# A transformer tower on one core: unread bf16 products on TensorE around the coupling layers and attention 3

### What does this kernel compute?

```python
def coupling(out):                      # layer 2, feed-forward
    gf = global_net(out.mean(axis=1))
    for _ in range(3):
        tf = sigmoid(gelu(gelu(gelu(out @ w1 + b1) @ w2 + b2) @ w3 + b3) @ w4 + b4)
        c = 0.1 + adaptive_range * (0.7 * gf + 0.3 * tf - 0.5) * 2.0
        out = out + c * twist(out)
    return out
def attention3(x):                      # gated linear attention, 4 heads
    gk = log_sigmoid(x @ Wgk1 @ Wgk2 + bgk2) / 16
    o = scan(x @ Wq / 8, x @ Wk, x @ Wv, gk)   # S = S * exp(gk) + k v ; o = q S
    g = x @ Wg
    return (o * rsqrt(mean(o * o) + eps) * w * silu(g)) @ Wo
h = layernorm(h + coupling(h))
h = layernorm(h + attention3(h))
h = layernorm(h + last_ffn(h))          # five dense layers with gates
```

### Which lines change?

Seven calls that issue 43 of the 46 unread products are taken out (one stands in a loop): five in each of the coupling cycles 1 and 2, six and five around the norm behind them, three and six in attention 3, three between the statistics of the norm behind attention 3 and ten after it. The three inside the norm before attention 3 stay. The helper `warm` itself is unchanged, and so is the bank that it writes.

```diff
                 for cyc in range(1, CYCLES):
-                    warm(5)
                     second(cyc, 0)
...
                 rotate([b for b in range(8) if b not in spare])
-                warm(6)
                 norm_half(5, "z_ffn2", between=3)
-                warm(5)
...
                 for f in HALVES:
-                    warm(3 * f)
                     pe.wait_ge(S["o3_sq"], f + 1)
...
-                warm(6)
                 for f in HALVES:
                     pe.wait_ge(S["o3_out"], f + 1)
...
-                norm_half(6, "z_attn3", between=3)
-                warm(10)
+                norm_half(6, "z_attn3")
                 rotate(range(8))
```

### What did one profiled run look like?

How to read it: one execution, slowest core, us unless ns; L and a number is a source line. 1 busy time by engine, 2 the same in 40 slices (tenths; PEclk the granted TensorE clock), 3 DMA queues, 4 the chain that set the end, 5 groups by cost and what they waited for, 6 DMA issues and landing times.

```text
span 583.3 us, 7573 instructions
## 1 busy us (share of the span) xinstructions
PE 516.8 (89%) x2890; PEld 402.7 (69%) x2890; DVE 366.5 (63%) x654; ACT 258.7 (44%) x459; POOL 138.4 (24%) x93
## 2 busy tenths in 40 slices
PE   4999997898879695799998879999787989999996
PEld 2666543765435353799998868686754876999995
DVE  1376779455886965586684563977355664755553
ACT  2442422137998550265543332443344624644421
POOL 0370000001585693066670005500000040000000
PEclk9999999899998997799999998999988998999999
DMA  9930000025000008900004000000493000000000
GB/s 302 314 136 0 1 2 0 1 81 244 1 0 1 1 0 344 431 9 1 0 2 146 1 0 1 1 2 1 151 436 145 1 0 2 1 1 0 1 1 22
DMA packets 5682, 40.59 MB, mean 70 GB/s; under 512 B 596, under 2 KB 1632, under 8 KB 4368
## 3 DMA queue, kind: packets, MB, share of 16 engines
q1 hardware_dynamic: 5648, 40.13, 17.6%
HBM read 39.80 MB, written 0.33 MB: 69 GB/s over the span
## 4 chain that ended last, share of the span: by engine, by line
PE 68%; DVE 19%; ACT 5%; issue 4%; POOL 3%; DMA 0%; POOLq 0%; DVEq 0%; ACTq 0%
PE bank L543 20%; PE bank L572 8%; PE bank L574 8%; PE bank L573 8%; PE bank L834 5%; DVE SCR L1393 2%; PE bank L600 2%; PE bank L651 2%; PE bank L661 1%; DVE PAT L1685 1%; DVE SCR L1671 1%; PE bank L724 1%; POOL SCR L2677 1%; PE bank L1136 1%; PE bank L1115 1%
## 5 line engine op out<-in xcount | busy, mean ns | idle before, releaser
L2696 POOL TENSOR_TENSOR BIG_R<-BIG,WTOK_R 128x768 fp32r<-128x768 f32 x24 | 46.6, 1957 | 42.5 <-ACT WTOK_R L2279 42.5
L543 PE MATMUL bank<-H,PAT 128*128 128x160 f32 (+1 forms) x256 | 37.5, 303 | 2.5 <-issue 1.2
L572 PE MATMUL bank<-PAT_R,BIG_R 128*128 128x320 f32 x128 | 39.6, 309 | 0.0
L543 PEld LDWEIGHTS bank<-H,PAT 128*128 128x128 f32 (+1 forms) x256 | 34.6, 187 | 5.6 <-issue 3.5
L2179 ACT ACTIVATE SQ<-ZX 128x320 f32<-128x320 f32 x16 | 7.5, 469 | 59.3 <-DVE ZX L1431 59.1
L572 PE MATMUL bank<-WTOK_R,BIG_R 128*128 128x320 f32 x96 | 31.7, 330 | 0.4 <-DVE SCR L1743 0.4
L543 PE MATMUL bank<-WTOK,BIG 128*128 128x512 f32 x72 | 31.1, 592 | 0.0
L1671 DVE TENSOR_TENSOR SCR<-SCR,bank 128x1280 f32<-128x1280 f32 x18 | 26.0, 1483 | 7.8 <-PE bank L817 7.8
L574 PE MATMUL bank<-WTOK_R 128*128 128x320 f32 x96 | 30.8, 321 | 0.0
L573 PE MATMUL bank<-WTOK_R 128*128 128x320 f32 x96 | 30.8, 321 | 0.0
L2331 ACT ACTIVATE SCR<-PAT 128x640 f32<-128x640 f32 x36 | 26.8, 825 | 8.0 <-PE bank L834 8.0
(11 more groups left out here) (415 smaller groups left out, 1395.6 us busy)
## 6 DMA issues: line engine op xcount, KB each, us to landing
BIG<-in_w_exp SPq DMA_DIRECT2D x2, 4608.0 KB, 13.4
BIG<-in_w_fh SPq DMA_DIRECT2D x2, 4096.0 KB, 22.6
PAT<-in_patches SPq DMA_DIRECT2D x16, 256.0 KB
PAT<-in_w_l SPq DMA_DIRECT2D x1, 4096.0 KB, 15.2
WTOK<-in_w_tok SPq DMA_DIRECT2D x1, 2304.0 KB, 15.1
PAT<-in_w_l SPq DMA_DIRECT2D x1, 2192.0 KB, 8.7
WMAM<-in_w_mam SPq DMA_DIRECT2D x1, 2048.0 KB, 18.0
WTOK<-in_w_f SPq DMA_DIRECT2D x1, 2048.0 KB, 7.8
```

The source lines that it names most:

```text
L543: ins = pe.matmul(out, w[:, k, m0:m1], x[:, k] if xs is None else xs(k), start=(k == 0), stop=(k == tiles - 1))
L572: pe.matmul(out, wl, x, start=(first and k == 0), stop=False)
L2696: pool.tensor_tensor(BIG_R[:, c], BIG[:, c], exact(exp_hi[e % 2][:, at:at + PART]), ALU.subtract).then_inc(*did("w_lo"))
```

### How fast was the old version?

| what | before |
|---|---|
| median of three runs | 586.06 us |
| profiled execution, its own time | 585.21 us |
| profiled execution, span | 583.3 us |
| mean granted TensorE clock, share of full speed | 0.966 |
| TensorE busy (products) | 516.8 us, 89% |
| VectorE busy | 366.5 us, 63% |
| ScalarE busy | 258.7 us, 44% |
| GpSimd busy | 138.4 us, 24% |
| chain of work that ended last | TensorE 68%, VectorE 19%, ScalarE 5%, issue 4% |
| the unread products, `warm` | 46, from 428.5 us on; 0.380 us median of one record |

### Faster or slower?

New time over old: 1.0136, so slower.

The changed kernel took 594.45 us, the median of 17 runs (590.55 to 597.55), against 587.40 us for the kernel before beside it (17 runs, 581.57 to 590.22). The ratio is 1.0136, 95% interval 1.0106 to 1.0166: slower by 8 us (7 us between the medians), where 2 us had been forecast. A second measurement, beside other runs of the kernel before, gave 595.06 against 589.57 us, ratio 1.0122 (1.0064 to 1.0180). The medians here are over all runs, while the ratios leave out runs over 1.5% above the fastest of the same kernel, and a ratio differs from the quotient of two medians by up to 0.003.

What follows compares the result with a forecast made beforehand. The prediction took TensorE (busy 89% of the span) to bound the kernel, in short pieces with a varying clock where the change acts. It summed -4.2 + 6 = +2 us to about 588 us, range 581.5 to 594 us.

Steps and rivals of the forecast that it cites:

- The mechanism: Around the removed products: they delay products behind them and fill gaps; without them thin stretches get thinner and TensorE's clock falls.
- four places: Cycles, first products of attention 3, its output product, start of last layer: a half-clock stretch each, losing about 1.5 us.
- -4.2 us of delay: Three groups on the chain of waits: next product's data is there 1.2, 1.6 and 1.4 us before the group ends.
- +6 us of lost clock: Four places from the cycles to the last layer: half-clock stretches lose about 1.5 us each, together 6 us.
- four stretches of about 3 us at half clock: Cycles, attention 3's first products, its output product, last layer's start: four more or longer half-clock stretches, about 3 us each.
- Half the length: At all four places: each half-clock stretch of about 3 us loses half its length, about 1.5 us.
- three groups on the chain of waits: Groups ending at 436.93, 451.57 and 485.22 us: removing them gains 1.2, 1.6 and 1.4 us.
- the third group: Norm behind the cycles: data there at 450.00 us, group ends at 451.57 us, so 1.6 us gained.
- The ten ahead of the last layer: Before the last layer: followed by 0.79 us of idle time, in a wait that ends later anyway; no gain counted.
- the 594 us: Start of the last layer: a longer clock fall there would give 594 us instead of about 588 us.
- the chance of 0.57: Whole kernel: time within 1% of before 0.57; faster by over 1% 0.15, slower by over 1% 0.28.

### Why was the prediction wrong?

The main cause of the measured outcome: without the unread products TensorE runs longer at half clock, 1.2 GHz, above all in the coupling cycles. There the granted clock is 0.50 for about 20 us in one piece, and the stage from the last product of cycle 0 to the norm behind the cycles grows from 15.47 to 17.41 us (in both profiles taken of the changed kernel, called first and second below). The other traces agree: this stage took 14.14 to 15.47 us in the three with its unread products at full width (512 columns), and 17.27 to 17.43 us in the four without them. The falls at the start of the last layer cost another 1.6 to 2.6 us (87.41 us before, 88.96 and 90.02 us after), those at the output product 1.5 to 2.7 us. With the sixteen products of the cycles (five, five and six) and the ten ahead of the last layer in place and the other seventeen gone, the kernel took 588.01 us, ratio 0.9990 (0.9947 to 1.0032): with those twenty-six no loss can be seen. Against 1.0136 and 1.0122 for the change, the ratio was 1.0029 (0.9991 to 1.0067) with the sixteen alone put back, 1.0070 (1.0034 to 1.0106) with the ten alone, and 1.0092 (1.0060 to 1.0124) with the seventeen alone. The three shares add up to more than the whole; the intervals are wide enough for that, and no run tells whether they overlap.

**The mechanism** in the prediction was right: the products fill gaps, without them TensorE spends more time at half clock, and this outweighs the delay that they cause. By the granted clocks between 428 and 510 us it fell three times before, for 10 us together; it also fell three times after, for 31 us in the first profile and 38 us in the second. The falls became longer, not more. The prediction named four places: the clock was then at half in the cycles, at the output product and at the last layer, and at the first products of attention 3 in one profile of two only (25.91 us after 25.45; 25.46 in the other). That it is the streaming, and not the instructions in the queue, is shown for the cycles by one trace with all 46 kept at 8 columns: 17.41 us at a clock of 0.57, the same as with none. (The runs of that kernel, in two groups around 590 and 597 us, do not settle it.) The Trainium skill, page "TensorE: Matmul & The Clock Gate", section "Part 1: The HAM clock gate", states that "the default state is throttled, and activity releases the throttle" and that the hardware does not count instructions. The traces agree with the second, with the numbers just given. What the clock is by default they do not show: the first 10 us of the kernel before, with 2.00 us of work for TensorE, stand at 1.00.

**What failed, stage by stage.** The forecast was -4.2 us of delay and +6 us of lost clock. Set beside the seven stages that both traces were cut into, from the last product of cycle 0 on (us against the kernel before):

| stage | forecast | first profile | second profile |
|---|---|---|---|
| coupling cycles 1 and 2 | -1.2 + 1.5 | +1.94 | +1.94 |
| norm behind them | -1.6 | -0.43 | -0.02 |
| attention 3, up to the statistics of its heads | +1.5 | +0.01 | +0.46 |
| these statistics | -1.4 | -1.08 | -1.08 |
| output product | +1.5 | +1.50 | +2.71 |
| next norm | 0 | 0.00 | -0.01 |
| last layer | +1.5 | +1.55 | +2.61 |
| together | +1.8 | +3.5 | +6.6 |

Two steps failed: the fall in the cycles, put at about 3 us of half clock (it was 20 us in the first profile and 24 us in the second), and the delays counted as gained in the cycles and in the norm behind them, 2.8 us, of which the norm gave back 0.02 to 0.43 us. The second profile, whose sum is near the 7 us between the medians, adds longer falls at the two dense places.

**The loss was mis-sized.** The prediction took four stretches of about 3 us at half clock, 12 us in all; it was 20 to 27 us more. The stretches were read off the kernel before, in which unread products stood behind each thin place. Without them, nothing in the cycles brought the clock back: a cycle has work for TensorE in groups of 0.8 to 1.4 us, some of them back to back, with waits of 0.5 to 1.3 us for activations and vector work between. So the first fall lasted until the norm behind the cycles, in the second profile until the first products of attention 3. By the mean clock of the stage, 11.6 us more of the cycles were at half clock (0.43 x 2 x 17.41 - 0.11 x 2 x 15.47). At the dense places one fall cost up to 2.7 us, since it can cover most of a stage.

**Half the length was right only in dense stages.** In the last layer TensorE is the limit (busy 83.53 of 88.96 us), and a fall costs a little under half its length (3.4 us of products at half clock cost 1.55 us, 5.7 us cost 2.61 us). In the cycles the activations and the vector work run on as before, and only the products on the chain grow (four products of a cycle from 0.81 to 1.45 us); 11.6 us more at half clock cost 1.94 us net.

**The gain was over-read.** The prediction took 4.2 us of delay off three groups on the chain of waits, as if their length were their own. It compared six products that took 2.56 us with five that took 1.83 us, but those five ran at a clock of 0.59 themselves; at full clock five take 1.19 us. Two of the delays were there because the group ran at half clock in that execution: five products took 2.25 us and six took 2.56 us. In a trace where the five of a cycle ran at full clock they took 1.19 us and ended 0.02 us after the data of the next product was there; in one where the statistics ran at full clock, that stage took 6.97 us with the products and 6.98 us without. So at full clock these two groups cost next to nothing: in the cycles there was nothing to gain then, and the 1.1 us gained in the statistics is what the fall of that one execution had cost there.

For the third group, the five behind the norm that follows the cycles, that norm got no shorter in one profile (7.94 us after 7.96) and 0.43 us shorter in the other: the 1.6 us went to products at half clock. Among these are the three unread products that the change leaves in the norm. They stand on its chain of waits, where the records of two took 1.06 us (452.17 us in the first profile); with all products 8 columns wide the norm took 6.92 us, at the same clock of 0.50 as the 7.94 us. How much of the 1.6 us can be had depends on the clock: with the sixteen of the cycles in place and the five out, the norm took 6.60 us in one trace and 7.56 us in another.

**The ten ahead of the last layer** were rightly put off the chain (they delay nothing: the norm in which they stand takes 6.40 us with them and without). That they keep the clock for the last layer was right too: put back alone, they returned it to 87.40 us.

**The range** of 581.5 to 594 us missed the 594.45 us by little, and the direction was forecast, but as too small to call: the chance of 0.57 stood on a change within 1%. That its upper end came so near is luck: the 594 us stood for a longer fall at the last layer, and that fall cost 1.6 to 2.6 us; the long one was in the cycles.

### What carries over to other kernels?

Judge filler products by the state of the clock at the dense work behind them and not by their own place on the chain of waits: a delay read from one execution may be there only because that execution was at half clock. When they are taken out, expect that a stage of small dependent products may stay at half clock until denser work comes, as here, and price it by the products on its chain (here from 0.81 to 1.45 us each group), and a dense stage by half the length of the fall. Fillers are needed where they stop a long fall in a thin stage or keep the clock for a dense one; here 26 of the 43 did all of that within the noise of the runs (ratio 0.9990, up to 1.0032).

### What did the runs show of the hardware that was not expected?

- In the first profile of the changed kernel the granted clock stayed at 0.50 from 434 to 452 us, while TensorE was never idle for more than 1.3 us and had work for 0.76 to 2.00 us of every 2 us.
- The scatter between executions of one kernel goes with the clock. Of 31 runs of the kernel before, the fastest took 583.72 us at a mean granted clock of 0.974 and the slowest 591.18 us at 0.955. A straight line through all 31 has 3.3 us for each 0.01 and leaves about a tenth of the variance. A single profile can therefore be several microseconds off in stages that no edit touched; the profiled executions of two other kernels, the same up to the end of cycle 0, reached that point 6 and 8 us later than the trace of before (434.14 and 436.23 against 428.07 us).
